# Prologue of a LoRA layer and paged attention kernel, reordered by batch; one weight split moved in a head's last step

**Trace summary.** How to read it: one execution, slowest core, us unless ns; L and a number is a source line. 1 busy time by engine, 2 the same in 40 slices (tenths; PEclk the granted TensorE clock), 3 DMA queues, 4 the chain that set the end, 5 groups by cost and what they waited for, 6 DMA issues and landing times.

```text
span 1160.7 us, 19903 instructions
## 1 busy us (share of the span) xinstructions
PE 1133.6 (98%) x6636; PEld 992.8 (86%) x6636; DVE 890.2 (77%) x2100; ACT 804.6 (69%) x2081; POOL 828.2 (71%) x1094
## 2 busy tenths in 40 slices
PE   8899999999999999999999999999999999999997
PEld 6578888888888888888888888888888888888886
DVE  6687777877787778777787778877777777887774
ACT  4367767766767777776677667677677766776764
POOL 6867767866777677777678676776777766876661
PEclk9999999999999999999999999999999999999999
DMA  7544321441333432343124323234324422321310
GB/s 246 127 129 108 74 64 46 128 102 45 74 85 84 105 73 58 106 110 73 42 69 126 94 55 73 62 103 109 74 45 120 108 65 48 73 65 46 73 55 28
DMA packets 185661, 97.76 MB, mean 84 GB/s; under 512 B 138324, under 2 KB 171348, under 8 KB 183512
## 3 DMA queue, kind: packets, MB, share of 16 engines
q1 hardware_dynamic: 175688, 62.15, 22.1%
q0 software_dynamic: 9728, 34.08, 10.3%
q10 hardware_dynamic: 144, 0.26, 0.1%
HBM read 77.60 MB, written 18.87 MB: 83 GB/s over the span
## 4 chain that ended last, share of the span: by engine, by line
PE 82%; DVE 8%; ACT 4%; POOL 4%; DMA 1%; issue 1%; SPq 0%; DVEq 0%; POOLq 0%
PE ps_r L286 12%; PE ps_r L287 11%; PE ps_r L288 11%; PE ps_s L452 10%; PE ps_s L286 6%; PE ps_o L286 6%; PE ps_s L287 6%; PE ps_s L288 6%; PE ps_o L288 6%; PE ps_o L287 6%; PE ps_r L419 2%; DVE prob L858 1%; ACT prob L610 1%; POOL rs L993 1%; POOL wqkv_lo L1032 1%; ACT pT_hi L623 1%
## 5 line engine op out<-in xcount | busy, mean ns | idle before, releaser
L610 ACT ACTIVATE prob<-prob,neg_max,rs 128x640 f32<-128x640 f32 x256 | 236.5, 924 | 147.2 <-DVE neg_max L864 147.2
L858 DVE CUSTOM_DVE_ANT_0 prob<-ps_s,mask 128x640 f32<-128x640 f32 x256 | 209.0, 816 | 121.1 <-PE ps_s L288 118.4
L987 POOL TENSOR_SCALAR prob<-prob,inv_sum 128x640 f32<-128x640 f32 x192 | 212.6, 1113 | 65.8 <-DVE inv_sum L869 64.0
L724 DVE TENSOR_TENSOR pT_lo<-ps_s,pT_hi 128x512 fp32r<-128x512 f32 x256 | 164.4, 683 | 24.1 <-ACT pT_hi L623 23.4
L287 PE MATMUL ps_r<-wqkv_lo,x1T_hi 128*128 128x512 f32 (+1 forms) x512 | 173.2, 338 | 0.0
L286 PE MATMUL ps_r<-wqkv_hi,x1T_hi 128*128 128x512 f32 (+1 forms) x512 | 173.2, 338 | 0.0
L288 PE MATMUL ps_r<-wqkv_hi,x1T_lo 128*128 128x512 f32 (+1 forms) x512 | 173.1, 338 | 0.0
L623 ACT ACTIVATE pT_hi<-ps_s 128x512 fp32r<-128x512 f32 x256 | 139.6, 600 | 46.4 <-PE ps_s L452 46.3
L452 PE MATMUL ps_s<-eye,prob 128*128 128x128 f32 x1280 | 164.2, 275 | 5.4 <-ACT prob L615 3.3
L452 PEld LDWEIGHTS ps_s<-eye,prob 128*128 128x128 f32 x1280 | 148.3, 141 | 24.6 <-ACT prob L615 5.2
L286 PE MATMUL ps_s<-kT_hi,qT_hi 128*128 128x320 f32 x512 | 159.0, 311 | 0.3 <-DVE qT_lo L724 0.3
(11 more groups left out here) (170 smaller groups left out, 2837.3 us busy)
## 6 DMA issues: line engine op xcount, KB each, us to landing
k_bounce<-kv_raw SPq DMA_DIRECT2D x64, 256.0 KB, 2.6
k_blocks<-k_bounce SPq DMA_DIRECT2D x256, 64.0 KB, 4.3
wqkv_raw<-wqkv SPq DMA_DIRECT2D x8, 1536.0 KB, 8.7
wo_raw<-wo SPq DMA_DIRECT2D x8, 1024.0 KB, 6.5
out<-acc SPq DMA_DIRECT2D x8, 256.0 KB, 2.4
wo_raw<-WT SPq DMA_DIRECT2D x4, 256.0 KB, 4.2
acc<-x SPq DMA_DIRECT2D x1, 1024.0 KB, 5.4
kv_raw<-kv,idx POOLq DMA_INDIRECT x64, 5.0
```

The costliest lines, as they stand in the source:

```text
L610: nc.scalar.activation(prob[:, h], prob[:, h], ACT.Exp, scale=rs[:, b % 2, h:h + 1], bias=neg_max[:, h:h + 1], accum_out=row_sum[:, h:h + ...
L724: return v.tensor_tensor(dst, whole, hi.bitcast(F32), ALU.subtract)
L858: v.tensor_tensor_reduce(out=prob[:, h].rearrange("p (a n) -> p a n", a=2), in0=ps_s[:, 2 * (h % 2):2 * (h % 2) + 2, 0:NH], in1=mask[:, b] ...
L987: q.tensor_scalar(prob[:, h], prob[:, h], inv_sum[:, h:h + 1], 1.0, ALU.mult, ALU.mult).then_inc(prob_pool, 1)
```

**Old kernel.**

- median of 3 runs: 1163.08 us (1163.05 to 1163.7)
- the profiled execution, its span: 1162.6 us, 1160.7 us
- TensorE busy, VectorE, ScalarE, GpSimd: 98%, 77%, 69%, 71%
- TensorE busy in 0 to 10, 10 to 20, ... 70 to 80 us: 8.07, 7.87, 9.59, 10.00, 10.00, 5.81, 9.65, 10.00 us
- its granted clock in the same stretches: 1.00, 0.83, 1.00, 1.00, 1.00, 0.83, 0.83, 1.00
- first scores of step 0: 61.87 us

**Task.**

```python
def lora_layer(x, adapter_mapping, W, b, lora_As, lora_Bs):      # B, T = 8, 128; 512 -> 512; R = 16
    base_out = einsum('bti,oi->bto', x, W) + b
    lora_h = einsum('bti,bir->btr', x, lora_As[adapter_mapping])
    return base_out + einsum('btr,bro->bto', lora_h, lora_Bs[adapter_mapping]) * 2
def attention(x, ...):                                          # D, HQ, HK = 128, 32, 8; 512 cached keys
    q, k, v = projections of x; q = rope(rmsnorm(q, q_norm_w), pos); k = rope(rmsnorm(k, k_norm_w), pos)
    # rope: cos and sin of pos * inv_freq, pos = cache_seqlens + arange(128)
    k_all, v_all = cached pages and new keys and values; scores masked where key >= cache_seqlens
    return einsum('bse,de->bsd', softmax(q k_all^T / sqrt(D)) v_all, Wo)
x = x + lora_layer(x, ...)
x = x + attention(x, ...)
```

**Change tried.** The LoRA output product becomes one float32r product: the stack over partitions holds h high, h high, h low against B high, B low, B high, padded to 81 rows (`STACK`). ScalarE and VectorE make these parts (`split_B`, `split_h`). TensorE's prologue runs each batch's linear product two batches ahead inside the loop. The angles are reduced once for sine and cosine together, and their work is spread over the batches. The rotary tables are built for two batches first (`FIRST`), the others in step 0. The masks come after the rotation. In a head's last step VectorE splits the last weight part after the fourth maximum, and accumulates before the rotation.

```diff
+STACK = 2 * PSIZE + R + 1
+FIRST = 2
...
+        h_s = [kT_hi[:, 1, L:NKEY], kT_lo[:, 1, L:NKEY]]
+        b_s = [oT_hi, oT_lo]
+        TOP, MIDDLE, BOTTOM = slice(0, R + 1), slice(PSIZE, PSIZE + R + 1), slice(2 * PSIZE, 2 * PSIZE + R + 1)
...
# sync: x[0:4] is loaded ahead of wqkv[0]; xT[6] right after it
# tensor
             def lora_out(b):
-                pe.wait_ge(h_ready, b + 1)
-                pe.matmul(lin_bank[b], h_b[b % NB], b_b[b % NB], start=False, stop=True).then_inc(lin_done, 1)
+                pe.wait_ge(b_hi, 2 * (b + 1))
+                pe.wait_ge(b_lo, b + 1)
+                pe.wait_ge(h_hi, 2 * (b + 1))
+                pe.wait_ge(h_lo, b + 1)
+                pe.matmul(lin_bank[b], h_s[b % 2][0:STACK], b_s[b % 2][0:STACK], start=False, stop=True).then_inc(lin_done, 1)
...
-            for b in range(EARLY):
-                linear(b)
+            linear(0)
+            linear(1)
             lora_h(0)
             pe.wait_ge(consts_in, 32)
             for b in range(B - 1):
-                lora_h(b + 1)
-                if EARLY <= b + 1 < B - 2:
-                    linear(b + 1)
+                if b + 2 < B - 2:
+                    linear(b + 2)
                 if b:
                     transpose_x1(b - 1)
+                lora_h(b + 1)
                 lora_out(b)
...
# scalar
+            def split_h(b):
+                act.wait_ge(h_done, b + 1)
+                if b >= 2:
+                    act.wait_ge(lin_done, b - 1)
+                nc.scalar.mul(h_s[b % 2][0:R], h_bank[b][0:R, 0:P], LORA_SCALE).then_inc(h_hi, 1)
+                act.wait_ge(h_hi, 2 * b + 1)
+                nc.scalar.activation(h_s[b % 2][PSIZE:PSIZE + R], h_s[b % 2][0:R].bitcast(F32), ACT.Copy).then_inc(h_hi, 1)
+            def split_B(b):
+                act.wait_ge(b_in[b % NB], 16 * (b // NB + 1))
+                if b >= 2:
+                    act.wait_ge(lin_done, b - 1)
+                nc.scalar.activation(b_s[b % 2][TOP], b_b[b % NB], ACT.Copy).then_inc(b_hi, 1)
+                nc.scalar.activation(b_s[b % 2][BOTTOM], b_b[b % NB], ACT.Copy).then_inc(b_hi, 1)
...
# vector
-            for b in range(B):
-                then(v.tensor_scalar(theta[:, b], invf_t, pos[:, b:b + 1], None, ALU.mult))
-            for b in range(2, EARLY):
-                split_xT(b)
-            for dst, quarter in ((sin_t, 0.0), (cos_t, 0.25)):
-                (8 operations of 128x512 for each)
+            split_xT(2)
+            split_xT(3)
+            reduce_angles, subtract_turns, quarter_turn: 4 + 3 + 4 operations of 128x512
...
             def masks(batches):
-                    then(v.tensor_scalar(mask[:, b, 0:L], key_pos, seq_f[:, b:b + 1], MASKED, ALU.is_ge, ALU.mult))
+                    v.tensor_scalar(mask[:, b, 0:L], key_pos, seq_f[:, b:b + 1], MASKED, ALU.is_ge, ALU.mult).then_inc(masks_ready, 1)
...
+            reduce_angles()
+            split_B(0)
+            split_h(0)
             for b in range(B - 1):
-                if EARLY <= b + 2 < B:
-                    split_xT(b + 2)
+                if b < 2:
+                    split_xT(EARLY + b)
+                if b == 0:
+                    subtract_turns()
+                if b == 1:
+                    quarter_turn()
+                if b == 3:
+                    split_wqkv(0, range(HALF_K))
+                if b == B - 2:
+                    split_xT(B - 1)
+                split_B(b + 1)
                 if b:
                     split_x1(b - 1)
                 add_linear(b)
-                if b == 2:
-                    split_wqkv(0, range(HALF_K))
+                split_h(b + 1)
                 if b == B - 3:
+                    split_xT(B - 2)
                     transpose_cache(0, 0)
+                    rope_q2(0, 0)
                     cache_lo(0, 0)
-                    masks(range(0, B // 2))
-                    rope_q2(0, 0)
                     rope_q3(0)
                     split_vnew(0, 0)
+                    masks(range(0, B // 2))
             split_q(0)
             split_k(0, 0)
             split_x1(B - 2)
-            masks(range(B // 2, B))
...
                     if bn == 0:
-                        if project_next:
-                            split_wqkv(g + 1, (1,))
                         inverse(s, 1)
                         maximum(s, b, 2)
                         maximum(s, b, 3)
+                        if project_next:
+                            split_wqkv(g + 1, (1,))
                         inverse(s, 2)
                         inverse(s, 3)
+                        accumulate(s - 1, (b - 1) % B)
                         if project_next:
                             rope_q2(s + 1, bn)
...
# gpsimd: gathers of A one semaphore each, interleaved with those of B; tables of batches 0 and 1 first
+            sin_table(sin_q, 0, 0, FIRST)
+            cos_table(cos_q, 0, 0, FIRST)
+            sin_table(sin_k, 1, 0, FIRST)
+            cos_table(cos_k, 1, 0, FIRST)
...
+            cos_table(cos_q, 0, FIRST, B)
+            sin_table(sin_q, 0, FIRST, B)
# and those of k for batches 2 to 7 in step 0, between its normalisations
```

More of the change, by code:

```diff
@@ L153, in cond_resid_kernel @@
         b_all = sb("b_all", [P, HID])
-        h_b = [h_all[slot * PSIZE:slot * PSIZE + R + 1] for slot in range(NB)]
+        h_s = [kT_hi[:, 1, L:NKEY], kT_lo[:, 1, L:NKEY]]
+        b_s = [oT_hi, oT_lo]
+        TOP, MIDDLE, BOTTOM = slice(0, R + 1), slice(PSIZE, PSIZE + R + 1), slice(2 * PSIZE, 2 * PSIZE + R + 1)
         b_b = [b_all[slot * PSIZE:slot * PSIZE + R + 1] for slot in range(NB)]
@@ L160, in cond_resid_kernel @@
         flat = prob[:, :, :].rearrange("p h n -> p (h n)")
-        theta, turns, sin_t, cos_t = (flat[:, i * B * HALF:(i + 1) * B * HALF].rearrange("p (b n) -> p b n", b=B)
-                                      for i in range(4))
+        theta, turns = (flat[:, i * B * HALF:(i + 1) * B * HALF].rearrange("p (b n) -> p b n", b=B) for i in range(2))
+        sin_t, cos_t = (wo_raw[:, i].rearrange("p (b n) -> p b n", b=B) for i in (2, 3))
         a_b = flat[:, REP * HID:].rearrange("p (b t r) -> p b t r", b=B, t=KT)
@@ L168, in cond_resid_kernel @@
         places += [kv_raw[:, 1, 2 * i:2 * i + 2].rearrange("p t n -> p (t n)") for i in range(2)]
-        places += [flat[:, 0:HID], wqkv_raw[:, 0, 0:HID]]
+        places += [flat[:, 2 * HID:3 * HID], wqkv_raw[:, 0, 0:HID]]
         xT_b = [place.rearrange("p (t n) -> p t n", t=KT) for place in places]
         rows_t = qk[:, 0:HALF + 2 * D]
-        invf_t, qw_t, kw_t = rows_t[:, 0:HALF], rows_t[:, HALF:HALF + D], rows_t[:, HALF + D:HALF + 2 * D]
-        minus_w_t = qk[:, HALF + 2 * D:2 * HALF + 2 * D + HALF].rearrange("p (w n) -> p w n", n=HALF)
-        key_t = flat[:, B * HALF:B * HALF + L]
+        invf_t = rows_t[:, 0:HALF]
+        w_t = wo_raw[:, 1, 0:2 * D].rearrange("p (w n) -> p w n", w=2)
+        minus_w_t = wo_raw[:, 1, 2 * D:3 * D].rearrange("p (w n) -> p w n", w=2)
+        key_t = flat[:, 3 * HID:3 * HID + L]
         key_pos = wo_raw[:, 0]
@@ L189, in cond_resid_kernel @@
         bias_in = sem("bias_in")
-        a_in = sem("a_in")
+        a_in = [sem(f"a_in{b}") for b in range(B)]
         b_in = [sem(f"b_in{slot}") for slot in range(NB)]
@@ L201, in cond_resid_kernel @@
         k_in = sem("k_in")
+        angle_step = sem("angle_step")
         angles_ready = sem("angles_ready")
@@ L204, in cond_resid_kernel @@
         table_step = sem("table_step")
-        TABLE_STEPS = 3 + 2 * 4
+        CONST_STEPS, TABLE_STEPS = 4, 4 + 4 * 4
         idx_ready = sem("idx_ready")
@@ L210, in cond_resid_kernel @@
         pos_permuted = sem("pos_permuted")
+        masks_ready = sem("masks_ready")
+        mask_tail = sem("mask_tail")
         ones_ready = sem("ones_ready")
+        warm_ready = sem("warm_ready")
         lwhi_ready = sem("lwhi_ready")
@@ L217, in cond_resid_kernel @@
         h_done = sem("h_done")
-        h_ready = sem("h_ready")
+        h_hi = sem("h_hi")
+        h_lo = sem("h_lo")
+        b_hi = sem("b_hi")
+        b_lo = sem("b_lo")
         lin_done = sem("lin_done")
@@ L323, in _ @@
                 sp.dma_start(xT_b[b], xT[b]).then_inc(xT_in[b], 16)
+            sp.dma_start(acc[:, 0:EARLY], x[0:EARLY].rearrange("b t n -> t b n")).then_inc(x_in[0], 16)
             sp.dma_start(wqkv_raw[:], wqkv[0]).then_inc(wqkv_in, 16)
-            sp.wait_ge(a_in, 16 * B)
-            sp.dma_start(acc[:, 0:EARLY], x[0:EARLY].rearrange("b t n -> t b n")).then_inc(x_in[0], 16)
-            sp.wait_ge(angles_ready, 1)
+            sp.dma_start(xT_b[B - 2], xT[B - 2]).then_inc(xT_in[B - 2], 16)
             sp.dma_start(key_t, keys).then_inc(keys_in, 16)
-            sp.dma_start(xT_b[B - 2], xT[B - 2]).then_inc(xT_in[B - 2], 16)
             store_pages(0)
-            sp.wait_ge(lin_done, EARLY)
+            sp.wait_ge(h_done, EARLY)
+            sp.wait_ge(xTlo_ready, EARLY)
             for b in range(EARLY, B):
@@ L340, in _ @@
```

(152 more changed lines are left out.)

32 lines of the change are left out of this document (6 added, 26 removed).

**Forecast.** The prediction took TensorE as nearly always busy, with two holes in the prologue and waits at the change of head. From 1163.1 us it took 7 us for the prologue and 7 us for seven head changes: 1149 us, range 1141 to 1157.

**Outcome.** Change in run time: +1.2%.

The changed kernel takes 1177.3 us (median of 4 runs, 1175.14 to 1178.39), the kernel before 1163.07 us beside it: the ratio is 1.0119, 95% interval 1.0103 to 1.0135. It is 14.2 us slower. The profiled execution took 1177.51 us with a span of 1175.7 us.

A forecast was written before the change was run, and what follows sets the result against it.

The forecast's parts named there:

- The stacked float32r product saves 5 to 6 us of TensorE: Prologue: one 512-column matmul replaces two float32 passes, about 0.7 us less for each of eight batches, 5 to 6 us.
- The new splits of B and h cost VectorE 7 us, and 7 of 12 us of the prologue's gain stay: Prologue: splits add 7 us to VectorE, roughly 5 us of angle work goes; 7 of a possible 12 us kept.
- The hole of 4.2 us before the query transposes goes when the masks follow the rotation: Prologue: TensorE's 4.2 us wait ended on VectorE, behind the mask work, which now comes after the rotation.
- Each change of head gains 1 us: Seven changes of head: weight part (0.87 us) and accumulation (0.60 us) move into VectorE's waits; 1 us each, 7 us.
- The way to a slower time that the prediction named: Longer per-batch ring starves TensorE about 1.5 us per batch, low clock, projections 0.5 us late: 1166 us; slower had 0.05.

**Why the prediction was wrong.**

The forecast was 1149 us (1141 to 1157) and 0.89 for faster; the kernel took 1177.3 us, 14.2 us slower. The main cause is where the change puts supporting work on the in-order engines: it makes ScalarE and VectorE split the small LoRA operands B and h ahead of work that TensorE waits for, and it issues the loads of B late. The largest part is the late loads of B: issuing them earlier, with all else of the change kept, brought the time from 1177.3 to 1170.0 us. The second is a new wait of TensorE for the low part of h at its first key transpose, 6.3 us, which no run removed without making another. The third is the late weight split at the changes of head, 4.2 us. Below, a query copy is ScalarE's copy of the transposed queries, made once in each of the 64 steps; its start tells when a step has come so far.

- *The stacked float32r product saves 5 to 6 us of TensorE.* Nearly right in its own term. The eight output products fell from 9.0 to 4.5 us of busy time; each took 0.56 us and not 0.47 us at most, as two of them fell into a stretch of low clock. TensorE's total fell only from 1133.6 to 1132.2 us; in the stretch of low clock its other work took longer too (eight small products 1.89 us against 1.05), and with B loaded early the total was 1130.0 us.
- *The new splits of B and h cost VectorE 7 us, and 7 of 12 us of the prologue's gain stay.* This step failed. The splits took 10.0 us and not 7, as some ran beside GpSimd's work, and the sum of VectorE's busy time never asked when B arrives. The old kernel read B only in TensorE's last small matmul of a batch. The new one reads it in ScalarE and VectorE, ahead of the splits of x and the addition that TensorE's transposes need. GpSimd issued the load of B of batch 4 behind 6.3 us of weight and value splits, and that of batch 6 behind a load of cached keys and values that itself waited 4.27 us for TensorE. ScalarE sat 4.89 and 4.21 us on their arrival, TensorE waited 8.7 us for the additions behind, and its granted clock was 0.53 in 40 to 50 us. With the loads early, the first query copy came 6.1 us sooner, the next 5.6 us.
- *The hole of 4.2 us before the query transposes goes when the masks follow the rotation.* It shrank to 1.0 us, and the copy of the transposed queries came 0.7 us sooner even in the stalled prologue. But the key transpose right behind now needs the low part of h of batch 7 from VectorE, where the old kernel needed only ScalarE's copy of h, and masks, three splits and an addition stood ahead of it: TensorE waited 6.3 us there. From the first query copy to the second it took 23.3 us in place of 17.2. Moving the masks behind the last split of x cut this wait to 2.3 us and made one of 2.3 us at the first maximum, 1176.9 us in all. Moving the low part of h forward moved the wait to the next transpose, 8.1 us, and gave 1175.4 us against 1170.0 without that move. Both runs point to the length of VectorE's row of work before the first scores as what takes back the prologue's gain; a run with a shorter row, which would show it, was not made.
- *What left the prologue costs nothing in step 0.* The prediction did not price it: the key tables of batches 2 to 7 and the second masks now run in step 0, and the next two steps took 4.17 us more. With the key tables alone back in the prologue 1.8 us of that returned. With the second masks back too, and the other moves, the two steps from the second to the fourth query copy took 35.3 us instead of 38.6 (34.4 before the change). The second masks alone were not tried.
- *Each change of head gains 1 us.* This step failed too: each became 0.6 us longer. The prediction put both moved operations into stretches in which VectorE waits anyway, and did not look at who reads the split. The last weight part is read by the projection of the queries, which reached it 1.1 us before it was ready, seven times. With that split alone put back, the 56 steps after the first head's start took 953.5 us, against 957.7 after and 953.6 before the change, and the kernel 1172.4 us. The accumulation's 0.60 us gave nothing that the time shows, as it only changed its place on the chain: in that run the rotation of the queries began right behind it, 0.2 to 0.3 us after its input was there, and TensorE's wait for the rotation's end grew from 4.1 to 6.5 us.

The way to a slower time that the prediction named, a longer chain for each batch (h to ScalarE twice, then VectorE, then TensorE) that starves TensorE, with a low clock and 0.5 us per change of head, was close in kind (it said 1166 us, with a 0.05 chance). It was given far too little weight. It put the cost on the chain's length in every batch; the runs showed two long waits for the arrival of B and one for the low part of h.

With the loads of B early, the weight split and both tables and masks back, and the low part of h first, the kernel took 1164.9 us (ratio 1.0018, 1.0008 to 1.0027). So placements explain 12.4 of the 14.2 us. TensorE's busy time was then 5.9 us below that of the kernel before, which fits the 5 to 6 us that the forecast gave the product; but TensorE waited 8.1 us for VectorE's row of work before the first scores, and no gain was left. Whether another order of that work would make the kernel faster stays open, and so does this kernel without the low part of h first, which made it slower where it was added alone.

**What to carry to other kernels.**

When an operand gets a preparation step on an in-order engine, its arrival gates everything behind that step: follow its load back to the issuing queue first. Before moving an operation out of a chain on its own engine, find the reader on the other engine and the time it reads. Moving one piece of a full row of work ahead of another only moved the wait in the two runs that tried it, so look for work that can leave the row. A move that takes an operation from behind a step to ahead of it on the same chain gained nothing here.

**What the runs showed of the hardware.**

The same VectorE operation took up to 3.9 times as long beside GpSimd's tables: a 17x512 split of B with both inputs in SBUF took 2.61 us against 0.68, four masks 3.88 us against 1.68, and the four copies ahead of the masks, in one run beside its tables and a value split, 3.22 us against 0.83. Splits with an input in PSUM stayed at 0.69 us beside GpSimd's work. The Trainium skill, page SBUF — State Buffer, section Who interferes with whom, says that a VectorE instruction with two SBUF inputs contends with a GpSimd instruction that reads SBUF, and that copies and `tensor_scalar` operations, which have a single input, can do so as well in a two-port mode, under an exclusive lock. The traces agree in which operations were slowed; they do not show the mode or the lock. A slip of about 1 us in VectorE's order, which put the masks beside the tables, was enough to cost 2.2 us.
